# Both exponentials of a slot at its head, ahead of all of its copies

**Profile.** One profiled execution on the slowest core, in us unless ns is written; L12 is line 12 of the kernel. 1 busy time (PEld: TensorE's weight loads), 2 busy tenths in 40 slices (PEclk: granted clock), 3 DMA queues, 4 the chain that ended last, 5 costly groups with the idle time before them and its releaser, 6 DMA issues. The chain is left out here.

```text
span 1757.3 us, 28151 instructions
## 1 busy us (share of the span) xinstructions
PE 1398.2 (80%) x10301; PEld 927.3 (53%) x10301; DVE 1092.7 (62%) x2231; ACT 874.8 (50%) x1281; POOL 584.4 (33%) x1142
## 2 busy tenths in 40 slices
PE   5678898998899889989989998999899874115555
PEld 3445655665656565656565656565656553014444
DVE  3226776666756665666576757675768764854553
ACT  2246575656466656565656555655567740001111
POOL 1403421452144214422442244124412320055664
PEclk8789999999899989998999899989999985556778
DMA  2052017001800170027002700260026011022221
GB/s 66 25 119 50 1 34 183 26 1 42 199 2 1 49 192 2 1 55 186 2 1 58 183 2 1 69 173 2 1 51 167 2 49 57 0 69 71 92 93 60
DMA packets 73202, 107.04 MB, mean 61 GB/s; under 512 B 12386, under 2 KB 56419, under 8 KB 73059
## 3 DMA queue, kind: packets, MB, share of 16 engines
q1 hardware_dynamic: 65872, 88.37, 20.1%
q0 software_dynamic: 6144, 16.79, 3.0%
q10 hardware_dynamic: 1042, 0.01, 0.0%
HBM read 20.98 MB, written 25.43 MB: 26 GB/s over the span
## 5 line engine op out<-in xcount | busy, mean ns | idle before, releaser
L901 ACT ACTIVATE probs<-scores 128x1024 f32<-128x1024 f32 x512 | 516.0, 1024 | 262.9 <-PE scores L677 146.2
L1148 DVE TENSOR_TENSOR prob_sum<-prob_sum,probs 128x512 f32<-128x512 f32 x640 | 429.7, 732 | 0.3 <-issue 0.3
L677 PE MATMUL scores<-query_stack,key_stack 96*128 96x256 f32 x2048 | 343.1, 307 | 41.6 <-ACT probs L901 37.7
L677 PEld LDWEIGHTS scores<-query_stack,key_stack 96*128 96x128 f32 x2048 | 277.5, 194 | 122.0 <-ACT probs L901 73.8
L697 PE MATMUL acc<-probs,v_sb 128*32 128x256 f32 x4096 | 298.5, 399 | 0.8 <-ACT probs L901 0.8
L934 POOL TENSOR_TENSOR attn_T<-acc_sb 128x256 f32<-128x256 f32 x64 | 61.4, 959 | 421.6 <-DVE acc_sb L1133 409.9
L719 PE MATMUL shared<-w_sb,chan 128*128 128x512 f32 (+1 forms) x512 | 192.8, 514 | 5.0 <-DVE chan L1057 5.0
L697 PEld LDWEIGHTS acc<-probs,v_sb 128*32 128x32 f32 x4096 | 116.9, 113 | 114.5 <-issue 40.6
L1440 ACT ACTIVATE zT<-zT_ps 128x256 f32<-128x256 f32 x64 | 24.4, 384 | 263.2 <-PE zT_ps L1262 195.7
L1271 PE MATMUL y_ps<-w_sb,zT 128*128 128x256 f32 x256 | 89.5, 485 | 77.9 <-DVE result L1430 55.9
L719 PE MATMUL shared<-chan,w1T 128*128 128x512 f32 x256 | 127.3, 623 | 6.9 <-DVE lo L1105 5.0
(11 more groups left out here) (162 smaller groups left out, 2028.0 us busy)
## 6 DMA issues: line engine op xcount, KB each, us to landing
query_stack<-hi SPq DMA_DIRECT2D x128, 128.0 KB, 2.4
key_stack<-hi SPq DMA_DIRECT2D x128, 128.0 KB, 2.5
x_sb<-in_x_dram SPq DMA_DIRECT2D x8, 1024.0 KB, 5.9
key_stack<-lo SPq DMA_DIRECT2D x64, 128.0 KB, 2.5
query_stack<-lo SPq DMA_DIRECT2D x64, 128.0 KB, 2.5
v_sb<-v_next SPq DMA_DIRECT2D x16, 512.0 KB, 3.7
out_dram<-resid SPq DMA_DIRECT2D x16, 512.0 KB, 4.3
tokens_scratch<-resid SPq DMA_DIRECT2D x16, 512.0 KB, 5.3
```

The costliest lines, as they stand in the source:

```text
L677: last = pe.matmul(score_ps[u % 2][:, QB * r:QB * (r + 1)], key_stack[stack, HG * g + r, P * kt:P * (kt + 1)], query_stack[stack, HG * g + ...
L901: act.activation(probs[:, u % PROBS, :], score_ps[u % 2][:, :], ACT.Exp, scale=DH ** -0.5) \
L1148: dve.tensor_tensor(total[:, part], probs[:, (u - 1) % PROBS, part] if kt == 1 else total[:, part], probs[:, u % PROBS, part], ALU.add).th ...
```

**Old kernel.**

| | before |
|---|---|
| median of three runs | 1758.3 us (1756.76 to 1758.91) |
| the profiled execution's own time | 1759.29 us, span 1757.3 us |
| PE busy | 1398.2 us (80%) |
| DVE busy | 1092.7 us (62%) |
| ACT busy | 874.8 us (50%) |
| POOL busy | 584.4 us (33%) |
| mean granted clock of TensorE | 0.888 of full speed |

**Reference program.**

```python
x = x + _L0_conv_ref(_gn(x), ...)              # front: q, k, v, layer norm of heads, k^T v, q times it
t = _to_tokens(x)
# _L1_attn_ref, 8 heads of 32, 1024 tokens of each image attend to each other
z = _ln_t(t)
q, k, v = ...                                  # einsum('bnd,ed->bne', z, w_qkv)
scores = jnp.einsum('bhnd,bhmd->bhnm', q, k) / sqrt(Dh)
attn = jax.nn.softmax(scores, axis=-1)
sa = jnp.einsum('bhnm,bhmd->bhnd', attn, v)
t = t + (jnp.einsum('bnd,ed->bne', sa, w_agg) + b_agg)
t = t + _L1_ffn_ref(_ln_t(t), ...)             # store: the gates' logits; experts run at the end
```

**Change tried.** ACT's program alone is changed. In each slot it computes both exponentials of the next pair and then does all of the slot's steps; before, it computed one, did half of the steps, computed the other and did the rest. The other engines' programs and all of the waits within a step stay as they are.

```diff
                 if k == 0:
                     exponential(0)
                     exponential(1)
-                first, second = slot.halves
                 if k is not None and k + 1 < pairs:
                     exponential(2 * k + 2)
                 elif units and n and plan[n - 1].pair == pairs - 1:
                     copy_acc(units // T - 1)
-                for st in first:
-                    step(*st)
                 if k is not None and k + 1 < pairs:
                     exponential(2 * k + 3)
-                for st in second:
+                for st in slot.steps:
                     step(*st)
                 if k and k % BLOCK_PAIRS == 0:
                     copy_acc(k // BLOCK_PAIRS - 1)
```

**Effect.** Run time went up by 2.2%.

With both exponentials at the head the kernel took 1796.4 us (median of 8 runs, 1794.03 to 1800.75), where the kernel before took 1758.48 us (8 runs, 1756.76 to 1761.02). The ratio is 1.0217, 95% interval 1.0205 to 1.0228: 38 us slower. The profiled execution after has a span of 1795.6 us.

A forecast was written before the change was run, and what follows sets the result against it. The prediction took TensorE as the fullest engine in the attention stages, busy 155.76 of 170 us. It summed 1758.3 + 7 (loss) - 3 (gain) = 1762 us, 0.2% slower, range 1751 to 1774.

The forecast's parts named there:

- the gain is small: TensorE's score matmuls wait 23.9 us for exponentials, partly in slots without copies; 3 us credited as gain.
- TensorE's two shared banks absorb the rest: Beyond about 7 us lost in slots of one or two steps, TensorE's two shared banks were to absorb delays.
- the wait for VectorE's additions as the source of the loss: At the slot's head the second exponential waits for VectorE's last addition of the previous slot, delaying copies; about 7 us lost.
- The loop: Additions through second exponential, copy (0.6 us), VectorE step (0.7), four additions (about 2.6): some 4.9 us, near TensorE's full slot.
- the loss per segment: Some seven slots of one or two steps in each of seven segments lose 0.15 us each, about 7 us.
- The 0.15 us: Loss assumed for each of some seven slots of one or two steps in each of seven segments.

**Why the prediction was wrong.**

**The main cause.** The attention of an image is a segment of 32 slots, each with two exponentials on ACT; slots are numbered from 0, and the shared banks are the two PSUM banks through which the other matmuls' results leave. With both exponentials at the head of every slot, TensorE ran out of work in a few slots of 32 because a step of ACT that it needed in the same slot or the next (a layer-norm row that it transposes, a copy out of a bank that it writes next, a square that it sums) now stood behind a second exponential. A stall was 0.4 to 0.9 us longer than before, and part of TensorE's matmuls ran at its lower clock besides. With those steps of six slots put ahead of the second exponential, and both exponentials still together at the head of the other 26 slots, the kernel took 1761.73 us instead of 1796.4, where the old one takes 1757.51. With the pair in two slots of 32 alone (8 and 9) it took 1777.72 us, and with the pair in three others (25, 28, 29) 1775.99 us.

**Slower was forecast, at 1762 us; 1796.4 was measured, outside the range of 1751 to 1774.** The direction was right and the loss was 38 us instead of 4, but most of it came from waits that the forecast put at nothing, so the direction is no support for its mechanism.

**Right: the gain is small.** The forecast credited 3 us for TensorE's waits for a late exponential, and these fell from 37.7 to 35.2 us.

**Failed: "TensorE's two shared banks absorb the rest."** The forecast looked only at copies that free a bank. Two of the four waits that grew are for the data itself, and for these no bank helps: the transposes need the layer-norm row (5.2 us of wait before, 13.8 after), and the norms' product needs the square (none listed before, 8.8 after). The other two are waits for a bank, and two banks did not absorb them: slot 9 has four matmul steps in its first half, and the third needs the bank that the copy of the first must free (2.1 us before, 7.5 after); the projections wait for VectorE's subtraction (4.1 before, 9.9 after). A second exponential right behind the first adds 0.92 us (1.94 for both, 1.02 for one), and slot 8's wait for its row went from 0.87 to 1.78 us, 0.91 more. The 0.87 us stood in the old trace: the row had no slack at all, so the delay of it passed to TensorE in full. The squares had next to none either, though no wait showed it: in slot 29 the product started 0.14 us after its square ended, and the late square cost it a wait of 0.94 us.

**Failed: the wait for VectorE's additions as the source of the loss.** The forecast had the second exponential wait at the head for a buffer that VectorE must first have summed. Exponentials waited 104.8 us for those additions before and 100.7 after. (The loop was also added up with about 2.6 us for four additions, where the timeline shows 2.48.) One part of that loop was real: late copy, late subtraction, additions behind it, late release of a bank. It cost slot 26 0.76 us, one slot behind its cause: with the pair in slot 25 and not in slot 26, slot 26 still grew by 0.91 us.

**Mis-sized: the loss per segment.** It was put at about 1 us in each of seven segments, seven slots at 0.15 us; six segments lost 6.4 us each. The 0.15 us was no reading of any row. Where one of the five slots with a late step (8, 9, 26, 28 and 29) was hit it lost 0.66 to 0.92 us without the clock.

**Missing: the clock.** Of the 41.8 us by which the stretch of the slots grew, 25.6 are idle time of TensorE and 16.25 are the same 9456 matmuls taking longer. Where TensorE fell to the lower of its two clock levels slots 8 and 9 lost 2.3 to 2.6 us instead of 0.9, and the four matmuls of one product took 1.91 us instead of 1.03. That these 16 us follow from the stalls is shown by the kernel with the needed steps ahead: its busy time was back at 1172.21 us, against 1172.45 before and 1188.70 with the pair ahead of everything. What the clock added to the stalls differed with the slots: with the pair in slots 8 and 9 alone TensorE was idle for 8.5 us more and busy for 11.8 more, and with the pair in slots 25, 28 and 29 alone it was idle for 15.9 more and busy for only 3.6 more. Why the one place cost more than the other stays open. The Trainium skill, "TensorE: Matmul & The Clock Gate", section "What's actually happening", says that the gate is set by how busy the engine has been recently. The traces agree in the sum, but not stall by stall: 1.78 us of idle time in slot 8 was followed by a granted clock of 0.51 in one segment and by 1.00 in the next.

**Why idle shares misled.** ACT was 50% busy over the span, so moving one of its instructions by 1 us looked free. But in slot 8 TensorE stopped at the transposes, and the product behind them, which needed nothing of that row, started only after them, 3.80 us into the slot (329.40 - 325.60) instead of 2.67 (327.60 - 324.93). The Trainium skill, "PSUM — Partial Sum Buffer", section "Engine vs sequencer instructions", says that ScalarE's queue is strictly first in, first out and that matmuls run in program order; this case's timeline agrees on both engines.

**What to carry to other kernels.**

When an instruction is moved ahead on a half-idle engine, list what it is moved past, and for each of those which instruction of the busiest engine needs it and whether that wait already shows in the trace. If it does (0.87 us before the transposes of slot 8), the delay is passed on in full, and once in every repetition. If it does not, compare the end of the one with the start of the other: the squares showed no wait before and 8.8 us after. The chain can also reach the next slot through a third engine, as from slot 25 to 26. Steps that another engine needs in the same slot go first, and work that is needed only in the next one, as these second exponentials are, goes behind them. With the needed steps of six slots ahead of the second exponential 35 of the 38 us came back.

**What was not expected of the hardware.**

- Twelve stalls, each about 0.9 us longer, raised TensorE's busy time by 11.8 us where the pair stood in slots 8 and 9 alone (1184.27 against 1172.45 us), while its waits for rows and copies grew by 10.9 us. Half of that price came through the clock.
- Slots with no change of their own moved by up to 2.5 us in single segments, as the stretches at the lower clock fell into other slots. With the pair in slots 25, 28 and 29 alone, slot 3 was 2.2 to 2.3 us longer in each of four segments and slot 7 was 1.7 us shorter in the same four. In one of these, segment 3, slot 7 had run at a granted clock of 0.51 for half of its length in the old kernel, and it ran at 1.00 throughout in that one. The old kernel's stretch:

```profile
668.96:672.37 3.41, 3.41 (x7) 1.12 (x5) 2.85 (x5) 1.02 (x1) 3.25 (x3) 0.51 0.02 5
```

So one segment is not enough to judge a slot by: the mean over all of them is.
